# Four fused graph layers on eight cores: chains of dependent operations split into one call each, attention weights signalled per head, every engine's list in a new order

## The chip, the cores and the metric

The kernel runs on the 8 NeuronCores of one Trainium2 chip (two dies, cores 0 to 3 and 4 to 7). The cores do not talk to each other: each takes four of the 32 graphs, and all load the same weights. The metric is the device time of the slowest core in microseconds.

## The reference, cut to what matters

Each graph has 256 nodes with 128 features and a sparse weighted 256 x 256 adjacency matrix `adj`. Four layers follow each other, each on `h = relu(layernorm(x))`, each added to `x`:

```
L0: norm = (rowsum(adj)+1e-6)^-0.5;  f_hom = norm * (adj @ (norm * (h@theta)));  f_het = h@W_h
    gate = sigmoid(h@W_t + b_t);     x += elu(gate*f_hom + (1-gate)*f_het)
L1: xn = layernorm(h)*gamma+beta;    A_norm = s_out * adj * s_in  (inverse roots of the degrees)
    x += softplus(xn@W_self + (xn - A_norm@xn)@W_neigh)
L2: agg = epsilon*h + adj@h;         x += silu(rmsnorm(agg@W1 + b1)*w) @ W2 + b2
L3: f = h@fc_w + fc_b (8 heads);     logits = f@q + (f@k)^T, masked by -1e9*(1-adj), leaky_relu
    x += sigmoid(concat(softmax(logits) @ f) @ fp_w + fp_b + h)
```

## The kernel before, in words

A graph's nodes lie as two halves (`R = 2`) of 128 partitions. Graphs are numbered `p = 0..3` on a core. All tiles live in SBUF for the whole run; the only traffic after the loads is three 4 KB copies a graph (`keys`, from `qk_cols` to `key_rows`) and the output. The eight PSUM banks are `ps_s` (2), `ps_t`, `ps_o` and `ps_x` (4); graphs 0 and 1 have two banks each for layers 0 to 2, graphs 2 and 3 one each. The score of a pair of nodes in a head is `q_i + k_j`, so one product of the rows `qk_cols` with `key_rows` gives the scores of two heads, a *unit* (`UNITS = 4` a graph). Layer 3's output projection is folded into the head features, so that `attend` sums the eight heads of a graph in `ps_o`.

There is no loop at run time and no scheduler: for each engine a list of calls is written out by hand, such as `gate_mix(2)` or `exp(1, 3, 0)`, in one fixed order, and each call issues its instructions in the engine's queue behind waits on semaphores. An instruction that waits holds up everything behind it on its engine. The orders of the five lists decide how the four graphs overlap.

**Start.** SyncE issues the loads of `x_in` and `A` for graphs 0 to 3 (L266), then the small vectors and weights. ScalarE's own queue issues the three projection weights, `b_t` and `w_self` (`load_weights`, L465), then loads its table, copies `pick` into `key_rows` (`prep_rows`, L482) and computes `rstd` (L499). VectorE takes the moments (`stats0`, L968; `stats`, L932, is `bn_stats`, a wait, `bn_aggr`), normalises graphs 0 and 1 (`normed0`), and sums the rows of `A` (`row_sums`, L950, `degrees`, L954). TensorE runs 11 calls of `keep_warm` (L1378, two products each of the identity, whose result nobody reads), then `adj_transpose(0)`, `adj_transpose(1)` (L1431), `transpose0(0)`, six more `keep_warm` calls, `adj_transpose(2)`, `project(0, 0)`, `project(0, 1)` (L1442), and a few calls later `hop0(0)` (L1459), the first product with the adjacency matrix. `project(p, 0)` waits for all four loads of `i_proj`, `hop0` for `project_out`'s copies on ScalarE.

**Layers 0 to 2.** VectorE carries most of it: `hop0_evac`, `gate_mix`, `elu_min`, `elu_out`, `residual0`, `stats1`, `hop1_evac`, `softplus_part`, `z_low`, `square_terms`, `hid_evac`, `residual2`. ScalarE does the logarithm and exponential pairs (`gate_sigmoid`, `softplus`, `rms`, `rstd`), evacuates PSUM (`project_out`, `mix1_out`, `zt_evac`) and changes its table for `silu`. GpSimd (POOL) has `normed_rows` and parts of graphs 2 and 3, and `mask(p)` (L369), which turns `A` into the additive mask once its transpose is taken.

**Layer 3.** For a unit `n = 4 p + u`: TensorE `scores` (bank 0, 1); VectorE `row_minimum` (L1125, adds the mask and takes the minimum of the negated scores) and `leaky` (L1138); ScalarE four `exp` (L612), with the row sums; VectorE `reciprocal` (L1144); POOL `normalise` (L411), four products, one for each head and half, with one signal at their end; TensorE `turn_weights` for head `j = 0, 1` (L1601), ScalarE or VectorE `et_evac` (L623, L1153), TensorE `attend` (L1617). Units (3, 2) and (3, 3) are normalised on VectorE by `normalise_unit` (L1162). `features_bias(p)` on POOL (L400, L402) is a ReLU and a sum into `ZH`. Last, `final_in`, `final_sigmoid`, `final_out` and the store. The wait that the change halves is this one:

```
def turn_weights(p, u, j):
    n = UNITS * p + u
    if j == 0:
        pe.wait_ge(weights_ready, n + 1)
```

Of the kernel before, what the change touches and what calls it, by code (L numbers as in the profile page):

```python
# [14 lines left out]
def four_layer_gnn_kernel(nc, x, adj, theta, w_h, w_t, b_t, gamma, beta, w_self, w_neigh, epsilon,  # L15
# [4 lines left out]
    ALU = mybir.AluOpType  # L20
# [4 lines left out]
    P = 128  # L25
# [24 lines left out]
    C_ADJ, C_0, C_1, C_Z, C_3, C_QK = range(1, 7)  # L50
# [5 lines left out]
    with ctx:  # L56
# [263 lines left out]
        def _(pool):  # L320
# [58 lines left out]
            def gate_mix(p):  # L379

                pool.wait_ge(mix_ready[p], E_HOP)
                pool.wait_ge(gate_ready[p], 4)
                pool.tensor_tensor(mix[p][:, :, :], mix[p][:, :, :], gate[p], ALU.mult).then_inc(mix_ready[p], 1)  # L383
                pool.wait_ge(mix_ready[p], E_GATED)
                pool.tensor_tensor(mix[p][:, :, :], mix[p][:, :, :], het[p], ALU.add).then_inc(mix_ready[p], 1)
# [9 lines left out]

            def features_bias(p):

                pool.wait_ge(normed[p], N_3)
                pool.wait_ge(p_folded, 1)
                pool.tensor_scalar(ZH[p][:, :, :], xn[p][:, :, :], 0.0, 1.0, ALU.max, ALU.mult).then_inc(relu_ready, 1)  # L400
                pool.wait_ge(relu_ready, p + 1)
# [3 lines left out]
            def normalise(p, u):  # L405
# [3 lines left out]
                for k in range(4):  # L409
# [5 lines left out]
            mask(0)  # L415
            normed_rows(3, 0)
            normed_rows(2, 0)
            prep_w1()
            gate_mix(2)
            mask(1)  # L420
            prep_eps()
            add_epsilon(0)
            residual0(2)
            x_plus_b2(0)
            gate_mix(3)
            prep_zero()
            normed_rows(2, 1)
            residual0(3)
            normed_rows(3, 1)
            mask(3)  # L430
            add_epsilon(1)
            add_epsilon(2)
            residual1(2)
            normed_rows(2, 2)
            add_epsilon(3)
            residual1(3)
            x_plus_b2(2)
            mask(2)
            x_plus_b2(1)
            normed_rows(3, 2)  # L440
            features_bias(0)
            normalise(0, 0)
            normalise(0, 1)
            normed_rows(2, 3)
            x_plus_b2(3)
            normalise(0, 2)
            normed_rows(3, 3)
            normalise(0, 3)
            normalise(1, 0)
            normalise(1, 1)  # L450
            normalise(1, 2)
            normalise(1, 3)
            normalise(2, 0)
            features_bias(1)
            normalise(2, 1)
            features_bias(2)
            normalise(2, 2)
            normalise(2, 3)
            normalise(3, 0)
            features_bias(3)  # L460
            normalise(3, 1)

        @block.scalar
        def _(act):
            def load_weights():  # L465
                act.dma_start(w_proj[:, 0:D], theta).then_inc(i_proj, LOADED)
                act.dma_start(w_proj[:, D:2 * D], w_h).then_inc(i_proj, LOADED)
                act.dma_start(w_proj[:, 2 * D:3 * D], w_t).then_inc(i_proj, LOADED)
                act.wait_ge(p_const, 1)
                act.dma_start(bt_pad[0:1, :], b_t.rearrange("(a n) -> a n", a=1)).then_inc(i_proj, LOADED)  # L470
                act.dma_start(w_self_sb[:, :], w_self).then_inc(i_l1, LOADED)
# [21 lines left out]
            def degree_roots(p):  # L493
                act.wait_ge(degrees_ready[p], V_DEGREES)
                act.activation(degc[p][:, :], degc[p][:, :], ACT.Ln).then_inc(roots_ready[p], 1)
                act.wait_ge(roots_ready[p], 1)
                act.activation(scl[p][:, :], degc[p][:, :], ACT.Exp, scale=-0.5).then_inc(roots_ready[p], 1)

            def rstd(p, norm):  # L499
# [3 lines left out]
                act.activation(lv[p][:, :], mv[p][:, :, 1], ACT.Ln, bias=guard[:, 0:1]).then_inc(rstd_ready[p], 1)  # L503
# [93 lines left out]
            def project_out(p, r):  # L597

                act.wait_ge(product_ready[p], M_PROJECT + r + 1)
                if r == 0:  # L600
                    act.wait_ge(roots_ready[p], 2)
# [1265 lines left out]
```

## Time and profile before

| | |
|---|---|
| time, median of 3 runs (lowest, highest) | 151.75 us (151.1, 152.67) |
| profiled execution, its own time | 153.23 us |
| its span on the slowest core (core 6) | 151.4 us |
| spans of the eight cores | 146.8, 148.1, 149.5, 149.2, 149.2, 147.4, 151.4, 147.0 us |
| busy: PE, DVE, ACT, POOL | 87%, 78%, 78%, 48% of the span |

The table is of one profiled execution. The span runs from a core's first instruction to its last; PE is TensorE, DVE VectorE, ACT ScalarE, POOL GpSimd. Products are pipelined and their ends modelled, so PE's busy share flatters it. Idle time before an instruction is put down to the event that ended it; where an engine is not the bound, its idle time costs nothing. Unless a row says otherwise, times are of core 6, from the start of its span.

### The profile page before, as it was taken

Reading aid. Unit: us, or ns where it says so; the run is one execution under the profiler, and the core shown is the slowest. Engines: PE = TensorE matmul, PEld = TensorE weight load, DVE = VectorE, ACT = ScalarE, POOL = GpSimd, SP = SyncE. Lnnn points to the kernel's source line nnn. Section 1 sums busy time; section 2 is a strip of 40 time slices with the busy share of each in tenths; the row PEclk is TensorE's granted clock in tenths of the full one; section 3 lists DMA queues with packets and bytes.
Section 4 is the critical chain, followed back from the end, with each engine's and each line's share of the span. In section 5 each row is a group of like instructions: output and inputs, shape, how many; then the busy total and the mean of one; then the engine's idle time right before and its main releaser. Section 6 shows DMA issues by size and latency. Waiting matters only on the chain.

```text
span 151.4 us, 3074 instructions; the slowest of 8 cores (146.8 to 151.4 us)
## 1 busy us (share of the span) xinstructions
PE 131.0 (87%) x913; PEld 115.1 (76%) x921; DVE 118.0 (78%) x501; ACT 118.7 (78%) x344; POOL 72.8 (48%) x122
## 2 busy tenths in 40 slices
PE   5839995997969899879999979899999997997990
PEld 5739774787857778658698969797998886887990
DVE  2068299999998998789999968778975995974832
ACT  1734897997758995698989969979799997896731
POOL 2010632008863733891041396948419999892000
PEclk9975899999999999999999999999999999999999
DMA  4698920000000000000000000000000000000003
GB/s 133 136 286 174 242 56 2 4 0 0 0 0 4 2 0 0 3 2 6 0 0 5 4 0 0 1 7 0 3 0 2 6 0 0 0 4 0 9 26 104
DMA packets 6669, 4.63 MB, mean 31 GB/s; under 512 B 649, under 2 KB 6270, under 8 KB 6654
## 3 DMA queue, kind: packets, MB, share of 16 engines
q1 hardware_dynamic: 6076, 4.19, 10.9%
q10 hardware_dynamic: 578, 0.26, 0.7%
q8 instruction: 7, 0.11, 0.4%
q14 instruction: 8, 0.07, 0.1%
HBM read 3.88 MB, written 0.52 MB: 29 GB/s over the span
## 4 chain that ended last, share of the span: by engine, by line
DVE 25%; PE 25%; POOL 24%; ACT 9%; issue 8%; DMA 5%; SPq 1%; POOLq 0%; DVEq 0%; ACTq 0%
POOL S L411 14%; PE ps_o L1617 8%; DMA A<-adj_dram 5%; POOL xn L375 5%; PE ps_x L1365 4%; PE ps_t L1601 3%; DVE st L935 3%; PE ps_s L1365 3%; ACT S L612 2%; DVE xn L946 2%; POOL ZH L400 2%; POOL ZH L402 2%; DVE S L1138 2%; PE ps_o L1365 2%; DVE G L1075 2%
## 5 line engine op out<-in xcount | busy, mean ns | idle before, releaser
L411 POOL TENSOR_SCALAR S<-S,rc 128x256 f32<-128x256 f32 x56 | 31.8, 585 | 20.9 <-DVE rc L1144 20.8
L1617 PE MATMUL ps_o<-G,ET 128*128 128x128 f32 x256 | 33.6, 277 | 0.1
L612 ACT ACTIVATE S<-S,nm 128x256 f32<-128x256 f32 x64 | 31.8, 503 | 0.7 <-DVE S L1138 0.7
L1617 PEld LDWEIGHTS ps_o<-G,ET 128*128 128x128 f32 x256 | 31.4, 192 | 1.1 <-issue 0.6
L1125 DVE CUSTOM_DVE_ANT_0 S<-ps_s,A 128x256 f32<-128x256 f32 x64 | 23.9, 419 | 3.6 <-issue 3.5
L1138 DVE SCALAR_TENSOR_TENSOR S<-S 128x1024 f32<-128x1024 f32 x16 | 20.3, 1268 | 0.0
L623 ACT ACTIVATE ET<-ps_t 128x512 f32<-128x512 f32 x20 | 11.8, 591 | 6.6 <-PE ps_o L1617 4.9
L1601 PE MATMUL ps_t<-ident,S 128*128 128x128 f32 x80 | 12.4, 277 | 2.7 <-POOL S L411 2.5
L1365 PE MATMUL ps_o<-ident 128*128 128x128 f32 x62 | 12.3, 349 | 1.7 <-POOL ident L326 1.7
L1601 PEld LDWEIGHTS ps_t<-ident,S 128*128 128x128 f32 x80 | 9.2, 141 | 4.9 <-POOL S L411 3.9
L1365 PEld LDWEIGHTS ps_o<-ident 128*128 128x128 f32 x62 | 11.2, 262 | 1.7 <-POOL ident L326 1.7
L612 ACT ACTIVATION_READ_ACCUMULATOR S<-S,nm 128x1 f32 x64 | 12.5, 195 | 0.0
L1365 PE MATMUL ps_s<-key_rows,qk_cols 128*128 128x512 bf16 x24 | 9.0, 382 | 1.1 <-DMA key_rows<-qk_cols 0.9
L474 ACT ACT_TABLE_LOAD x4 | 5.1, 1283 | 3.2 <-issue 3.2
L1601 PE MATMUL ps_x<-ident,S 128*128 128x128 f32 x48 | 7.2, 273 | 0.1
L580 ACT ACTIVATE G<-ps_x 128x512 f32<-128x512 f32 x12 | 7.1, 590 | 0.0
L369 POOL TENSOR_SCALAR A<-A 128x512 f32<-128x512 f32 x4 | 2.5, 618 | 9.5 <-ACT AT L489 9.3
L1365 PE MATMUL ps_x<-y,AT 128*128 128x128 f32 x48 | 6.5, 279 | 0.4 <-ACT het_gate L604 0.3
L503 ACT ACTIVATE lv<-mv,ln_guard 128x2 f32<-128x2 f32 x12 | 3.5, 290 | 4.0 <-DVE mv L940 4.0
L383 POOL TENSOR_TENSOR mix<-mix,het_gate 128x256 f32<-128x256 f32 x2 | 1.5, 726 | 10.7 <-DVE mix L982 10.6
L1365 PEld LDWEIGHTS ps_x<-y,AT 128*128 128x128 f32 x48 | 5.9, 191 | 0.9 <-ACT y L602 0.8
L935 DVE BATCH_NORM_STATS2 st<-x_in 128x6 f32<-128x128 f32 x8 | 1.9, 278 | 6.0 <-DMA x_in<-x_dram 6.0
(261 smaller groups left out, 365.8 us busy)
## 6 DMA issues: line engine op xcount, KB each, us to landing
A<-adj_dram SPq DMA_DIRECT2D x4, 256.0 KB, 7.9
x_in<-x_dram SPq DMA_DIRECT2D x4, 128.0 KB, 7.3
w_sb<-L_gnn_W_dram SPq DMA_DIRECT2D x2, 256.0 KB, 6.0
G<-L_gnn_fc_w_dram SPq DMA_DIRECT2D x1, 512.0 KB, 7.8
G<-L_gnn_fp_w_dram SPq DMA_DIRECT2D x1, 512.0 KB, 8.9
out_dram<-x_in SPq DMA_DIRECT2D x4, 128.0 KB, 2.0
rmsw_rows<-L_gnn_rms_weight_dram SPq DMA_DIRECT2D x1, 256.0 KB, 7.8
key_rows<-qk_cols SPq DMA_DIRECT2D x12, 4.0 KB
```

What stands on the lines that cost most here:

```text
L375: last = pool.tensor_scalar(xn[p][:, r, :], src[:, r, :], mv[p][:, r, 0:1], rs[p][:, r:r + 1], ALU.subtract, ALU.mult)
L411: last = pool.tensor_scalar(weights, weights, rc[n % RING][:, k:k + 1], 1.0, ALU.mult, ALU.mult)
L474: act.preload_act_table_set("natural_log_exp_and_others")
L580: act.activation(G[p][:, k // 2, 4 * (k % 2):4 * (k % 2) + 4, :].rearrange("p h d -> p (h d)"), feature_banks[p][k % 2][:, :], ACT.Copy).t ...
L612: ins = act.activation(scores_, scores_, ACT.Exp, bias=nm[n % RING][:, k:k + 1], scale=-1.0, accum_out=sm[n % RING][:, k:k + 1])
L623: act.activation(ET[j][:, :, :].rearrange("p a n -> p (a n)"), turn_banks[p][j][:, :], ACT.Copy)\
L935: last = dve.bn_stats(st[p][:, r, :], src[:, r, :])
L1125: last = dve.tensor_tensor_reduce(S[n % RING][:, j, i, :], ps_s[i][:, j * N:(j + 1) * N], A[p][:, i, :], 1.0, 3e38, ALU.add, ALU.min, mx[n ...
L1138: dve.scalar_tensor_tensor(out=flat, in0=flat, scalar=SLOPE, in1=flat, op0=ALU.mult, op1=ALU.min)\
L1365: return pe.matmul(dst, left, right, start=start, stop=stop)
L1601: last = pe.transpose(turn_banks[p][j][:, m * N + i * P:m * N + (i + 1) * P], S[n % RING][:, j, i, m * P:(m + 1) * P], ident[:, :])
L1617: last = pe.matmul(ps_o[:, i * D:(i + 1) * D], ET[j][:, m, i * P:(i + 1) * P], G[p][:, m, h, :], start=(h == 0 and i == 0 and m == 0), sto ...
```

## The change

No arithmetic is changed, and each engine issues the same work. Three things are different.

1. Calls that held several dependent operations are cut: on ScalarE `load_weights`, `degree_roots`, `rstd`, `gate_sigmoid`, `mix1_out`, `softplus`, `zt_evac`, `rms`, `silu`, `project_out`; on VectorE `prep_pick`, `prep_b1`, `prep_logits`, `prep_w1`, `prep_qk_split`, all `stats`, `degree_masks`, `gate_mix`, `residual2`, `split_logits`; on POOL `gate_mix` and `features_bias`. In the order of a list another call can stand between the pieces.
2. The weights are normalised and signalled per head, on POOL and on VectorE, and `turn_weights` waits for its own head.
3. All five lists but SyncE's have a new order. `keep_warm` is called 31 times in both; at the start 9 times instead of 11.

`zt_evac` and `zt_rows` now signal one after the other, and the constant `C_Z` for which `z_low` waits moves up by one. `project(p, 1)` of graphs 2 and 3 waits for one semaphore more.

```diff
-            def normalise(p, u):
+            def normalise(p, u, j):
                 n = UNITS * p + u
                 pool.wait_ge(recip_ready, n + 1)
-                for k in range(4):
+                for k in (2 * j, 2 * j + 1):
                     weights = S[n % RING][:, k // 2, k % 2, :]
                     last = pool.tensor_scalar(weights, weights, rc[n % RING][:, k:k + 1], 1.0, ALU.mult, ALU.mult)
                 last.then_inc(weights_ready, 1)
...
             def turn_weights(p, u, j):
                 n = UNITS * p + u
-                if j == 0:
-                    pe.wait_ge(weights_ready, n + 1)
+                pe.wait_ge(weights_ready, 2 * n + j + 1)
...
-            def features_bias(p):
+            def features_relu(p):
+                pool.wait_ge(normed[p], N_3)
+                pool.tensor_scalar(ZH[p][:, :, :], xn[p][:, :, :], 0.0, 1.0, ALU.max, ALU.mult).then_inc(relu_ready, 1)
+
+            def features_bias(p):
...
             def zt_evac(p):
                 act.wait_ge(product_ready[p], M_NEIGHBOUR)
-                act.activation(zt_high[p][:, :], layer_banks[p][0][:, 0:R * P], ACT.Copy)
+                act.activation(zt_high[p][:, :], layer_banks[p][0][:, 0:R * P], ACT.Copy).then_inc(columns_ready[p], 1)
+
+            def zt_rows(p):
+                act.wait_ge(product_ready[p], M_NEIGHBOUR)
                 act.activation(zt[p][:, :], layer_banks[p][0][:, 0:R * P], ACT.Copy).then_inc(columns_ready[p], 1)
```

The heads of the lists, before and after, cut to the stretch up to `hop0(0)` and what follows it:

```
PE before: keep_warm(11) adj_transpose(0) adj_transpose(1) transpose0(0) keep_warm(5) keep_warm(1) adj_transpose(2)
  project(0,0) project(0,1) prep_short transpose0(1) adj_transpose(3) hop0(0) project(1,0) ...
PE after: 9 x keep_warm(1) adj_transpose(0) transpose0(0) keep_warm(1) project(0,0) project(0,1) adj_transpose(1)
  keep_warm(1) adj_transpose(2) hop0(0) adj_transpose(3) prep_short transpose0(1) ...
DVE before: prep_pick prep_guards stats0(0) stats0(1) normed0(0) row_sums(0) degrees(0) stats0(2) stats0(3) row_sums(1)
  normed0(1) row_sums(3) gate_clamp(0) degrees(1) row_sums(2) prep_short hop0_evac(0) ...
DVE after: prep_pick stats0(0) prep_guards aggregate0(0) normed0(0) row_sums(0) stats0(1) degrees(0) aggregate0(1)
  row_sums(1) stats0(2) degree_masks(0) aggregate0(2) gate_clamp(0) normed0(1) stats0(3) row_sums(2) hop0_evac(0)
  degrees(2) gate_mul(0) aggregate0(3) gate_add(0) degrees(1) elu_min(0) row_sums(3) elu_out(0) ...
ACT before: load_weights table_log_exp prep_rows(0) rstd(0,0) rstd(1,0) adj_evac(0) adj_evac(1) relu_ht0(0)
  degree_roots(0) ...
ACT after: load_theta load_w_h prep_rows(0) load_w_t table_log_exp log_var(0,0) rstd(0,0) load_b_t adj_evac(0)
  relu_ht0(0) degree_logs(0) log_var(1,0) load_w_self rstd(1,0) degree_roots(0) project_rows(0,0) ...
```

POOL's list in the attention stage, and ScalarE's around unit (1, 3):

```
POOL before: ... normed_rows(3,2) features_bias(0) normalise(0,0) normalise(0,1) normed_rows(2,3) x_plus_b2(3)
  normalise(0,2) normed_rows(3,3) normalise(0,3) (1,0) (1,1) (1,2) (1,3) (2,0) features_bias(1) normalise(2,1)
  features_bias(2) normalise(2,2) (2,3) (3,0) features_bias(3) normalise(3,1)
POOL after, (p,u) for the two calls of a unit: ... features_relu(0) normed_rows(3,2) (0,0) (0,1) features_bias(0)
  x_plus_b2(3) mask(1) normed_rows(2,3) (0,2) normed_rows(3,3) features_relu(1) (0,3) (1,0) (1,1) mask(3) (1,2) (1,3)
  (2,0) features_bias(1) features_relu(2) features_bias(2) (2,1) features_relu(3) (2,2) (2,3) features_bias(3)
  (3,0) (3,1)
ACT before: ... exp(1,3,0) et_evac(1,0,1) cols_evac(3) g_evac(2,1) et_evac(1,1,0) exp(1,3,1) exp(2,0,0)
  et_evac(1,1,1) exp(2,0,2) exp(2,0,1) exp(1,3,2) g_evac(2,2) exp(1,3,3) ...
ACT after: ... exp(1,3,0) g_evac(2,1) cols_evac(3) et_evac(1,1,0) exp(1,3,1) et_evac(1,1,1) exp(1,3,2) exp(2,0,0)
  exp(1,3,3) ...
```

## Rows read from the trace of the kernel before

**Rows 1.** Spans of the cores and mean granted TensorE clock.

```profile
core 0: 146.8 us, clock 1.000
core 6: 151.4 us, clock 0.977
```

**Rows 2.** Timeline (start us, us, what), `hop0(0)` on cores 0 and 6.

```profile
13.03 1.16 PE L1365 MATMUL ps_s<-y,AT 128*128 128x128 f32 x8
18.12 1.06 PE L1365 MATMUL ps_s<-y,AT 128*128 128x128 f32 x8
```

**Rows 3.** Timeline, `adj_transpose(1)` on cores 0 and 6, idle time before it.

```profile
7.75 0.66 PE L1431 MATMUL ps_x<-ident,A 128*128 128x128 f32 x4 [0.54 <-DMA A<-adj_dram]
10.11 1.11 PE L1431 MATMUL ps_x<-ident,A 128*128 128x128 f32 x4 [2.81 <-DMA A<-adj_dram]
```

**Rows 4.** Busy us by stage: PE, PEld, DVE, ACT, POOL; granted clock, DMA, GB/s.

```profile
10.00:18.00 8.00, 7.89 (x36) 6.95 (x37) 4.16 (x17) 5.08 (x25) 2.16 (x3) 0.63 0.94 231
18.00:44.00 26.00, 22.20 (x153) 18.81 (x151) 24.96 (x110) 21.57 (x65) 10.92 (x22) 1.00 0.07 16
44.00:66.00 22.00, 18.21 (x124) 15.62 (x125) 19.61 (x84) 17.85 (x46) 12.95 (x20) 1.00 0.01 2
113.00:137.50 24.50, 22.19 (x171) 19.51 (x172) 19.13 (x80) 22.31 (x72) 23.45 (x34) 1.00 0.01 2
137.50:151.40 13.90, 10.16 (x88) 9.73 (x87) 6.56 (x18) 5.41 (x13) 0.00 (x0) 1.00 0.13 38
```

**Rows 5.** ScalarE's and VectorE's start (timeline); loads and stores, us to landing.

```profile
3.17 1.28 ACT L474 ACT_TABLE_LOAD   x1 [3.17 <-issue]
4.46 1.91 ACT L482 ACTIVATE key_rows<-pick 128x2048 bf16<-128x2048 f32 x1
6.59 0.20 ACT L505 ACTIVATE rs<-lv 128x2 f32<-128x2 f32 x1
9.39 0.57 DVE L946 TENSOR_SCALAR xn<-x_in,mv,rs 128x128 f32<-128x128 f32 x2
...
A<-adj_dram SPq DMA_DIRECT2D x4, 256.0 KB, 7.9
w_self_sb<-L_gnn_W_self_dram ACTq DMA_DIRECT2D x1, 64.0 KB, 7.1
out_dram<-x_in SPq DMA_DIRECT2D x4, 128.0 KB, 2.0
```

**Rows 6.** Timeline: warm-up, projections of graph 1, VectorE's `row_sums(3)` and `degrees(1)`.

```profile
1.65 4.66 PE L1365 MATMUL ps_o<-ident 128*128 128x128 f32 x22 [1.65 <-POOL ident L326]
19.01 0.81 PE L1365 MATMUL ps_x<-w_proj,ht 128*128 128x384 f32 x2
19.88 0.81 PE L1365 MATMUL ps_x<-w_proj,ht 128*128 128x384 f32 x2
...
13.88 0.68 DVE L952 TENSOR_REDUCE sums<-A 128x2 f32<-128x512 f32 x1
18.28 0.33 DVE L957 TENSOR_SCALAR degc<-sums 128x2 f32<-128x2 f32 x1
```

**Rows 7.** POOL and VectorE around the moved calls; exponentials; waits (us, times, longest).

```profile
51.59 0.62 POOL L369 TENSOR_SCALAR A<-A 128x512 f32<-128x512 f32 x1
87.36 2.61 POOL L375 TENSOR_SCALAR xn<-XH,mv,rs 128x128 f32<-128x128 f32 x2 [2.89 <-ACT rs L505]
113.07 4.74 POOL L411 TENSOR_SCALAR S<-S,rc 128x256 f32<-128x256 f32 x8 [5.47 <-DVE rc L1144]
117.79 1.06 POOL L400 TENSOR_SCALAR ZH<-xn 128x256 f32<-128x256 f32 x1
...
90.76 0.42 DVE L1082 TENSOR_TENSOR XH<-ps_x,mix 128x256 f32<-128x256 f32 x1 [1.21 <-POOL mix L362]
...
L612 ACT ACTIVATE S<-S,nm 128x256 f32<-128x256 f32 x64 | 31.8, 503 | 0.7 <-DVE S L1138 0.7
...
PE ps_t L1601 <- POOL S L411: 2.5, 3, 1.3
```

More of the change, by code:

```diff
@@ L428, in _ @@
             residual0(3)
+            prep_zero()
+            mask(2)
             normed_rows(3, 1)
-            mask(3)
[L431 to L453, printed above, removed]
+            mask(0)
+            add_epsilon(2)
+            x_plus_b2(0)
+            add_epsilon(1)
+            residual1(2)
+            x_plus_b2(2)
+            normed_rows(2, 2)
+            residual1(3)
+            x_plus_b2(1)
+            add_epsilon(3)
@@ new lines, in _ @@
+            features_relu(0)
+            normed_rows(3, 2)
+            normalise(0, 0, 0)
+            normalise(0, 0, 1)
+            normalise(0, 1, 0)
+            normalise(0, 1, 1)
+            features_bias(0)
+            x_plus_b2(3)
+            mask(1)
+            normed_rows(2, 3)
+            normalise(0, 2, 0)
+            normalise(0, 2, 1)
+            normed_rows(3, 3)
+            features_relu(1)
+            normalise(0, 3, 0)
+            normalise(0, 3, 1)
+            normalise(1, 0, 0)
@@ L1186, in _ @@
+            hop0_evac(0)
+            degrees(2)
+            gate_mul(0)
+            aggregate0(3)
+            gate_add(0)
+            degrees(1)
+            elu_min(0)
             row_sums(3)
-            gate_clamp(0)
-            degrees(1)
-            row_sums(2)
+            elu_out(0)
+            degree_signs(0)
+            degree_masks(2)
+            residual0(0)
             prep_short()
-            hop0_evac(0)
-            gate_mix(0)
-            degree_masks(1)
-            elu_min(0)
@@ L1216, in _ @@
-            hop1_evac(0)
+            stats1(0)
+            degree_signs(2)
+            aggregate1(0)
+            gate_clamp(1)
+            centre1(0)
+            centred_stats(0)
+            centred_aggregate(0)
+            variance1(0)
+            prep_l1()
+            hop0_evac(1)
+            normed1(0)
+            gate_mul(1)
+            gate_clamp(2)
+            gate_add(1)
+            prep_w1()
+            elu_min(1)
+            prep_w1_low()
+            hop0_evac(2)
+            elu_out(1)
```

848 lines of the change are left out of this document (509 added, 339 removed).

## The prediction

> **What bounds the kernel now.** I read the spans of the cores first. All eight run the same program on graphs of the same size, yet core 0 needs 146.8 us and core 6 151.4 [rows 1]. So I looked in TensorE's order of time for the point where they part. `hop0(0)`, the first product with the adjacency matrix of graph 0, starts at 13.03 and at 18.12 us [rows 2]. Span minus this start is 133.8 and 133.3 us; the other six cores give 133.2 to 134.0. The execution is thus a **head**, which differs from core to core by 5 us, and a **body** of 133.5 us, which does not.
>
> What makes the head long stands one step earlier: `adj_transpose(1)` is second in TensorE's list and waits for graph 1's matrix, 0.54 us on core 0 and 2.81 us on core 6 [rows 3], although nothing of graph 0 needs it. On core 6 the granted clock is 0.63 in the mean of 10 to 18 us [rows 4], the engine having idled before it: part of that stretch is at 1.2 GHz, the rest at 2.4.
>
> Busy times by stage show what holds the body [rows 4]. VectorE is busy 24.96 of 26.00 us from 18 to 44, and 19.61 of 22.00 from 44 to 66. From 113 to 137.5 four engines are crowded: PE 22.19, ACT 22.31, POOL 23.45 of 24.50. After 137.5 only TensorE's 10.16 of 13.90 matter.
>
> The profiled execution took 153.23 us, its slowest core 151.4; 1.83 us lie around the span. The median of the runs, 151.75, is 1.5 us lower. By the split above that is a slowest core whose `hop0(0)` starts at about 16.6 instead of 18.1 (an estimate: 151.75 - 1.83 - 133.3).
>
> **The change, part by part.**
>
> *Head, TensorE.* Its list becomes nine warm-up calls, `adj_transpose(0)`, `transpose0(0)`, one warm-up call, both projections of graph 0, and only then graphs 1 and 2 and `hop0(0)`. `normed0(0)`, at 9.39 us now because `stats0(1)` stands in front and waits for the load of graph 1 [rows 5], moves ahead of it. It then needs only `rstd(0, 0)`, which ends at about 6.8 today and 6.1 afterwards. Graph 0's transposed rows can be out of PSUM at 8.4: the transposes end at 7.3, and two evacuations and the ReLU are 1.1 us of ScalarE.
>
> *Head, ScalarE's queue.* Here the change adds a wait. The fourth load that `project(0, 0)` waits for, `b_t`, was issued at 2.16; it now stands behind `prep_rows(0)` (1.91 us), the table load (1.28) and `rstd(0, 0)` [rows 5], so issued at 1.7 + 1.9 + 0.5 + 1.3 + 0.5 = 5.9 and ended at 6.4. Its landing is not shown. From below, the output stores land in 2.0 us, in a quiet stretch; from above, `w_self` on the same queue took 7.1 [rows 5]. So 8.4 to 13.5. It is one small packet, but it stands behind the 64 KB of `W_t` and in the full traffic of the inputs, nearer to the second row in place and to the first in size; I take 10.0. `w_self` itself is issued last, near 10, and is needed by `prep_l1` only, behind the whole LayerNorm of graph 0: nothing.
>
> *Head, the sum.* Two projections of 0.87 us at the higher clock (19.01 to 19.88, [rows 6]), two groups of transposes of 0.44 and a warm-up call of 0.2 make 2.8 us; at the lower clock, where the same product takes 0.21 us instead of 0.11, nearly twice that, 4.7 with what the weight loads hide. `hop0(0)` starts at 12.8 or 14.7; I take 14.0 on the slowest core, nearer to the second, as the engine will have idled just before. Against 18.1 in the profile that is -4.1; against the 16.6 of the median, -2.6. Graph 2's matrix is issued at 3.27 and lands in about 7.9 [rows 5], 11.2, in time.
>
> *Work moved into the body.* VectorE is the bound right behind `hop0(0)`, and its list now has `row_sums(3)` (0.68), `aggregate0(3)`, `degrees(1)` (0.33, [rows 6]) and `prep_short` behind `hop0_evac(0)` instead of ahead of it: +1.2 us. Bounds: 0.0 if it fills the 3.4 us that VectorE idles from 18 to 66, 1.5 if every instruction also moves what follows.
>
> *Splitting the chains* (LayerNorm, gate, ELU, softplus, RMS, logits). No instruction is added; between two dependent ones another graph's work can now stand. The longest idle times in the chains are short, so I price it at 0 +/- 1 us. One split gives nothing: `z_low` still waits for both copies of the hop product, the second now further back.
>
> *POOL's list.* The masks of graphs 1 and 3 move from the first half into the attention stage. `x_plus_b2(3)` comes before `normed_rows(2, 3)`: the 2.89 us that POOL waits there [rows 7] take the bias and the sum, and one mask of 0.62, and VectorE's wait of 1.21 us for that sum goes. Little else waits at that point, so about half of that wait: -0.5.
>
> *The crowded stage.* POOL begins its run of normalising at 113.07, after 5.47 us of idling for a reciprocal that waits for the fourth exponential of unit (1, 3) [rows 7]. In ScalarE's new list three calls fewer stand before it, 0.50 us each [rows 7]: -1.5. `features_relu(1)`, 1.06 us, leaves POOL's run: -1.1. And with two signals a unit, the transposes of the first head start after two of the four products (1.8 to 2.9 us for four): of the 2.5 us that the transposes wait for POOL [rows 7] perhaps half goes. These do not add: the stage cannot get shorter than its next engine, and PE and ACT have 2.3 and 2.2 us free. I take -1.5, with 0 and -2.3 as ends. What is late next is ScalarE's exponentials.
>
> *The tail.* The last weights, `normalise_unit`, are signalled by halves on VectorE, but TensorE does not idle there between 137.3 and 147.7: it hides that. If it ran ahead, 0.6 us of products would lie open. 0.
>
> **Sum** against the profiled execution: 153.23 - 4.1 + 1.2 - 0.5 - 1.5 = 148.3. Against the median: 151.75 - 2.6 + 1.2 - 2.0 = 148.4.
>
> **The rivals.**
>
> *Given back in the body.* VectorE bounds 18 to 66 and nothing in the change takes work from it. For it: 44.6 of 48 us busy. Against: the spans follow `hop0(0)` one to one, so an earlier start has so far always reached the end. With no gain from POOL's list: 150.4; with 0.9 more lost between graphs 1 and 3, 151.3.
>
> *The clock stays low.* Twenty-two warm-up products take 4.66 us on core 6, 0.21 each, while the eight of `hop0(0)` take 0.11 each (18.12 to 19.01, [rows 2, 6]): the engine begins at the lower level. Today warm-up products run until 6.3. Eighteen end at 5.5, and the engine then idles until the matrix lands, and again until `b_t` does; on core 6 the clock fell behind an idle time of 2.81 us [rows 3, 4]. If the whole front of graph 0 and its hop run low, 14.7 and 0.9 for the hop, +1.6 on the forecast: 150.0. The Trainium skill says it in TensorE: Matmul & The Clock Gate, section "What's actually happening": "the default state is throttled, and activity releases the throttle"; by that rule fewer warm-up calls and a hole behind them speak against this change. The fall on core 6 agrees.
>
> *Slower: `b_t` is late.* All eight cores wait for it where today only some wait for graph 1. If it lands like `w_self`, at 13.5, into a slow engine, `hop0(0)` starts at 13.5 + 4.7 = 18.2 everywhere, and without gains in the body the time is 18.2 + 133.5 + 1.2 + 1.8 = 154.7. It decides from a start of 16.7 on (18.7 if the body gains its 2.0). Against it: a packet of 0.5 KB need not wait for 128 others.
>
> **How the numbers follow.** 1% of this kernel is 1.5 us, about what can be told from no change: below 150.2 is faster, above 153.3 slower. The forecast, 146.8 to 150.2, gets 0.46, and a better case (start at 12.8, the crowded stage down to its next engine, near 145.4) 0.10. "Given back" gets 0.20, of which 0.05 lies below 150.2 and 0.02 above 153.3; the clock, about evenly on both sides of 150.2, 0.11, of which 0.05 below; `b_t` 0.13, of which 0.10 above 153.3. Together faster 0.66, same 0.22, slower 0.12. The range runs from 145.4 to 152.2: above it lie most of the late `b_t`, below it some of the better case.
>
> **What would show it.** `hop0(0)` near 14 us on every core, and spans within 2 us of each other, show the head right; span minus that start near 131.5, the body. POOL should start its long run about 1.5 us earlier relative to `hop0(0)`, and the waits of the transposes for POOL fall to about 1 us. The forecast is wrong if TensorE sits idle before `project(0, 0)` past 11 us, if the body is above 133.5, or if new waits of VectorE or ScalarE appear between 18 and 66.

## The result, and the profile after

The changed kernel takes 142.94 us (median of four runs, 142.68 to 143.62) beside 151.55 us (151.1 to 152.67) for the kernel before in the same series. The ratio is 0.943, with a 95% interval of 0.937 to 0.949. Forecast were 148.4 us and a range down to 145.4, so the gain is about two and a half times the one forecast. Ratios leave out slow executions, most of them with a lower clock on one die, so a ratio can differ a little from the quotient of two medians.

The prediction split the execution at the start of `hop0(0)` into a head and a body. The same split of the profile after, first the spans, then the start of `hop0(0)` on cores 0 and 6 in the timeline (start, duration, what):

```profile
core 0: 140.7 us, clock 0.976
core 1: 139.2 us, clock 1.000
core 6: 140.0 us, clock 0.970
core 7: 140.9 us, clock 0.972
...
16.37 1.06 PE L1590 MATMUL ps_s<-y,AT 128*128 128x128 f32 x8
15.93 1.06 PE L1590 MATMUL ps_s<-y,AT 128*128 128x128 f32 x8
```

The spans are now within 1.7 us of each other, against 4.6 between cores 0 and 6 in [rows 1]. `hop0(0)` starts at 14.9 to 16.6 us, where it started at 13.03 to 18.12 [rows 2]. The median of the eight cores went from 14.9 to 16.0: the head became even, not short. The body is 124.0 to 124.4 us on every core, against 133.2 to 134.0. **All of the gain, 9.3 us, is in the body**, for which the forecast had 0.8.

The body in three parts, on core 6: `hop0(0)` to the first scores (the layers), from there to the first `attend`, from there to the end. Columns as in [rows 4]. Of the kernel before:

```profile
18.12:65.94 47.82, 40.23 (x274) 34.25 (x274) 44.41 (x193) 39.24 (x111) 23.68 (x41) 1.00 0.04 9
65.94:81.36 15.42, 15.00 (x96) 12.43 (x97) 15.18 (x61) 14.35 (x37) 4.55 (x8) 1.00 0.01 2
81.36:151.40 70.04, 62.45 (x485) 56.46 (x489) 51.83 (x216) 55.88 (x169) 41.33 (x63) 1.00 0.03 9
```

Of the changed kernel:

```profile
15.93:60.32 44.39, 42.55 (x296) 37.11 (x296) 41.80 (x197) 38.58 (x120) 24.68 (x43) 1.00 0.04 11
60.32:72.21 11.89, 11.37 (x71) 9.21 (x71) 11.68 (x56) 11.24 (x31) 3.40 (x6) 1.00 0.01 2
72.21:140.00 67.79, 63.74 (x507) 59.02 (x511) 53.79 (x222) 58.26 (x175) 43.87 (x66) 0.99 0.04 10
```

The layers are 3.4 us shorter, and from the first scores to the end 5.8. The marks do not enclose quite the same work: `head_features(0, 0)`, three products and some 0.7 us of TensorE, stands behind the first scores in the old order and ahead of them in the new one. In the layers TensorE is not idle for 7.6 us any more but for 1.8, which looks as if it were the bound; VectorE is at 93 and 94%. The experiments have to say which of the two it is.

The waits that the change was about (longest first, us in total, times, longest), on core 6:

```profile
POOL S L415 <- DVE rc L1308: 16.2, 8, 6.0
PE ps_s L1590 <- DMA bt_pad<-L_gnn_b_t_dram: 2.6, 1, 2.6
ACT ET L677 <- PE ps_t L1826: 1.3, 3, 0.8
```

TensorE's wait for the weights, 2.5 us in [rows 7], is gone from the list; its wait for `b_t` is new.

### The profile page after: what moved, and what is told of

It is laid out like the page before. It is cut to its first block, busy times and chain, and to the rows that moved or that the text cites. A ratio compares the mean times of both kernels' runs of the same rounds, so it can differ in the third digit from the quotient of the medians.

```text
span 140.9 us, 3105 instructions; the slowest of 8 cores (139.2 to 140.9 us)
## 1 busy us (share of the span) xinstructions
PE 130.0 (92%) x921; PEld 115.0 (82%) x921; DVE 112.4 (80%) x501; ACT 117.4 (83%) x345; POOL 73.0 (52%) x122
## 3 DMA queue, kind: packets, MB, share of 16 engines
q1 hardware_dynamic: 6076, 4.19, 12.5%
## 4 chain that ended last, share of the span: by engine, by line
PE 72%; DVE 11%; ACT 9%; DMA 3%; issue 2%; ACTq 1%; DVEq 0%
PE ps_o L1842 20%; PE ps_x L1590 20%; PE ps_s L1590 12%; PE ps_t L1826 6%; PE ps_x L1826 4%; PE ps_o L1590 3%; DMA bt_pad<-L_gnn_b_t_dram 3%; ACT key_rows L514 3%; PE ps_x L1594 2%; PE ps_x L1656 2%; PE ps_x L1768 1%; PE ps_t L1590 1%; DVE st L1064 1%; ACT L615 1%; ACT L506 1%
## 5 line engine op out<-in xcount | busy, mean ns | idle before, releaser
L415 POOL TENSOR_SCALAR S<-S,rc 128x256 f32<-128x256 f32 x56 | 31.3, 577 | 16.3 <-DVE rc L1308 16.3
L1842 PEld LDWEIGHTS ps_o<-G,ET 128*128 128x128 f32 x256 | 32.0, 192 | 0.8
L666 ACT ACTIVATION_READ_ACCUMULATOR S<-S,nm 128x1 f32 x64 | 12.7, 198 | 0.0
L375 POOL TENSOR_SCALAR xn<-x_in,mv,rs 128x128 f32<-128x128 f32 x4 | 3.4, 856 | 16.9 <-ACT rs L541 16.9
L1826 PE MATMUL ps_t<-ident,S 128*128 128x128 f32 x80 | 12.1, 273 | 0.0
L1590 PEld LDWEIGHTS ps_o<-ident 128*128 128x128 f32 x62 | 10.4, 236 | 1.7 <-POOL ident L326 1.7
L1590 PE MATMUL ps_s<-key_rows,qk_cols 128*128 128x512 bf16 x32 | 11.2, 382 | 0.0
L1590 PEld LDWEIGHTS ps_x<-w_sb,G 128*128 128x128 f32 x48 | 5.6, 192 | 0.7 <-issue 0.7
L1590 PE MATMUL ps_x<-w_high,zt_high 128*128 128x512 f32 x12 | 6.0, 499 | 0.0
L1590 PE MATMUL ps_x<-w_sb,G 128*128 128x128 f32 x48 | 5.8, 276 | 0.2 <-ACT G L620 0.2
L1826 PEld LDWEIGHTS ps_x<-ident,S 128*128 128x128 f32 x48 | 5.7, 142 | 0.1
```

What stands on the lines that cost most here:

```text
L375: last = pool.tensor_scalar(xn[p][:, r, :], src[:, r, :], mv[p][:, r, 0:1], rs[p][:, r:r + 1], ALU.subtract, ALU.mult)
L415: last = pool.tensor_scalar(weights, weights, rc[n % RING][:, k:k + 1], 1.0, ALU.mult, ALU.mult)
L666: ins = act.activation(scores_, scores_, ACT.Exp, bias=nm[n % RING][:, k:k + 1], scale=-1.0, accum_out=sm[n % RING][:, k:k + 1])
L1590: return pe.matmul(dst, left, right, start=start, stop=stop)
L1826: last = pe.transpose(turn_banks[p][j][:, m * N + i * P:m * N + (i + 1) * P], S[n % RING][:, j, i, m * P:(m + 1) * P], ident[:, :])
L1842: last = pe.matmul(ps_o[:, i * D:(i + 1) * D], ET[j][:, m, i * P:(i + 1) * P], G[p][:, m, h, :], start=(h == 0 and i == 0 and m == 0), sto ...
```

## The experiments

I give a body as the median of the eight cores of the one profiled execution. Where the body should be equal it came out within 0.3 us (124.1 to 124.3 in three kernels with the new order, 133.5 and 133.6 in two with the old one), though single cores can lie 1.5 us off (132.6 to 135.2 in `split_unit`). The kernels with added work and `new_pool_list` were executed once. Theory A was that the order fills TensorE's idle time; the rivals were the per-head signals, VectorE, and one stage alone.

**Which part of the change.** Five kernels combine old and new order, and one and two signals a unit. "Old order" is that of before, with the split calls one behind the other. In the mixtures one order holds up to the first `scores`, and what is left comes in the other.

`split_only`: the new functions, old order.

```
 every engine's list: normalise(0, 0, 0), normalise(0, 0, 1), ...   # order of before
 turn_weights: pe.wait_ge(weights_ready, 2 * n + j + 1)             # per head, as after
```

> The new functions (chains split into one call each, weights signalled per head), every list in the order of before. Theory A (the gain is the order: TensorE was idle 11.9 us between its first hop0 product and the end, is idle 2.6 us after, and the difference of 9.3 us is the gain): nothing to speak of comes back, 150.6 to 151.8 us, body (span less the start of the first hop0 product) 132.5 to 134. Theory B (split chains and per-head signals give the gain, since turn_weights no longer waits for a whole unit): 143 to 146 us.

148.67 us, ratio 0.979 (0.970 to 0.987), body 131.1. Not theory A's "nothing", and not theory B's whole gain: 2.4 us of 9.3 in the body.

`split_unit`: the same with one signal a unit.

```
-                pe.wait_ge(weights_ready, 2 * n + j + 1)
+                pe.wait_ge(weights_ready, 2 * n + 2)
```

> The chains split as in the change, every list in the order of before, and each turn_weights waiting for both heads of its unit: the splitting alone. The kernel with the per-head wait and this order has a body (span less the start of the first hop0 product) of 130.9 to 132.3 us against 133.2 to 134.0 before, all of it behind the first attend. Theory A1 (per-head signals are the whole of it): body 133.2 to 134.0, time 150.5 to 152 us. Rival A2 (the split calls and their own signals are): body 131 to 132, time 148 to 149.5 us.

150.83 us, ratio 0.998 (0.995 to 1.001), body 133.6, as before the change. Splitting the chains gives nothing by itself; the 2.4 us are the signals'. TensorE's waits for the weights (the group of its transposes: busy, mean ns, idle before and what ended it), `split_unit` on core 6:

```profile
L1826 PE MATMUL ps_t<-ident,S 128*128 128x128 f32 x80 | 12.4, 277 | 2.7 <-POOL S L415 2.5
```

and `split_only` on core 6:

```profile
L1826 PE MATMUL ps_t<-ident,S 128*128 128x128 f32 x80 | 12.2, 275 | 0.6 <-POOL S L415 0.4
```

`unit_signal`: the changed kernel with the wait of `split_unit`, that is new order with one signal.

```
-                pe.wait_ge(weights_ready, 2 * n + j + 1)
+                pe.wait_ge(weights_ready, 2 * n + 2)
```

> The changed kernel, but each turn_weights waits for both heads of its unit, as before the change. Theory A: the new order leaves slack of a head's normalising (some 1.5 us) in front of most turns, 142.8 to 143.8 us. Theory B (per-head signals are what lets TensorE start its transposes early): 145 us or more.

147.16 us, ratio 0.974 (0.965 to 0.983), body 128.2: theory A, by which the new order leaves slack in front of most turns, was wrong. In the new order the signals are worth 4.0 us, more than in the old one. Without them TensorE waits again:

```profile
L1826 PE MATMUL ps_t<-ident,S 128*128 128x128 f32 x80 | 12.5, 280 | 2.5 <-POOL S L415 1.5 <-DVE S L1326 0.8
```

`early_new`: new order up to the first scores, old behind. `late_new`: the reverse.

```
 PE:   87 calls in one order | the rest in the other
 DVE: 134, ACT: 128, POOL: 28 or 29
```

> Lists in the new order up to the first scores, in the old order of what is left from there. Theory A: TensorE's idle time goes in both stages, 3.4 us up to the first scores and 5.9 us behind it, so this one has the first part alone: 147.0 to 148.5 us. Rival C (VectorE bound the layers and was relieved there, the stage behind it only follows): most of the gain, 143 to 145.5 us. Rival D (the attention stage's order gives all): 150.5 to 151.8 us.

> Lists in the old order up to the first scores, in the new order of what is left from there. Theory A: 5.9 us of the gain, 145.0 to 146.5 us. Rival C: little, 149 to 151 us. Rival D: all of the gain, 142.5 to 144 us.

146.76 us (ratio 0.970, 0.964 to 0.977), body 127.5, and 144.47 us (0.954, 0.945 to 0.962), body 127.7 (two cores at 128.8 and 128.9, the others at 127.4 to 127.8). Each order takes about the same from 131.1, 3.6 and 3.4 us, and 131.1 - 3.6 - 3.4 is within 0.1 of the changed kernel's 124.2. With the signals in place the two orders add: **signals 2.4, order of the layers 3.6, order of the attention stage 3.4**. Signals and order do not add in this way. Taken last, the signals are worth 4.0 (`unit_signal`), and without them both orders together are worth 5.4 (133.6 to 128.2) and not 6.9.

`new_pool_list`: `split_only` with POOL's list alone in the new order.

```
 POOL: -mask(0), normed_rows(3, 0), normed_rows(2, 0), prep_w1, ...
 POOL: +normed_rows(2, 0), normed_rows(3, 0), prep_w1, gate_mul(2), ...
```

> The new functions in before's order, with POOL's list alone in the new order. VectorE's operations that meet POOL's lasted 4.4 us too long in the old order's layers, 3.3 in the new. If POOL's list sets these meetings: VectorE's busy time in the layers 43 to 44 instead of 44.6 us, and the stage 0.5 to 1.5 us shorter than 48.1. If it takes the lists together: 47.8 to 48.6, nothing. The attention stage as in the old order, 82.9 us.

Body 128.2, 2.9 us of the order's 6.9 from this one list. On core 6 the layers fell from 48.06 to 47.12 us, with VectorE's busy time down from 44.57 to 43.58, and the stage behind them from 82.9 to 81.1, where I had expected nothing. What the other lists give by themselves was not tried.

**Which engine bounds the layers.** `no_warm`: the changed kernel without the 20 calls of `keep_warm(1)` behind `hop0(0)`, two products each. `tensor_load`: with 20 more such calls. `vector_load`: with 20 copies more on VectorE. `vector_load_old`: these in the old order.

```
 no_warm:      hop0(0), ..., - keep_warm(1)  (20 times)
 tensor_load:  hop0(0), ..., + keep_warm(1)  (20 times) ..., scores(0, 0, 0)
 vector_load:  hop0_evac(0), ..., + dve.tensor_copy(extra_out[:, k, :], ident[:, :])  (20 times)
```

> The changed kernel without the 20 warm-up products behind the first hop0 product. If TensorE is the bound and they stand in its way, each takes its 0.22 to 0.25 us with it: 4 to 5 us less, 138 to 139 us. If they only fill idle time: 142.4 to 143.4 us, TensorE's idle time in the layers up by 4 us and more. If they hold the clock: part of the stretch at the 1.2 GHz level and 145 us or more.

> The changed kernel with 20 extra warm-up products of 0.22 to 0.25 us spread between the first hop0 product and the first scores. Theory V: TensorE has, with its 20 warm-up products there, 6 us of room, some of it in the wrong places: 0.5 to 2 us longer, body 124.8 to 126.3. Theory T: 4.4 to 5 us longer, body 128.6 to 129.2.

> The changed kernel with 20 extra VectorE copies (ident, 128x128, some 0.2 us each by the cast of the same size at 0.22) spread between the first hop0 eviction and the first row minimum; nothing uses them. Start of hop0 to first scores is 44.4 to 44.7 us in the changed kernel. Theory V (VectorE bounds the layers, as taking out 20 warm-up products there gave nothing): that stage 3 to 4.5 us longer, body 127 to 129. Theory T (TensorE bounds them): under 1 us.

> The new functions in before's order, with 20 extra VectorE copies in the layers. In the new order they lengthened the layers by 2.3 us. If VectorE bounds the layers in the old order as well (busy 44.6 of 48.1 us): 2 to 3.5 us, first hop to first scores 50.1 to 51.6. If the old order's layers were held by waits between engines, with room on VectorE: under 1.5 us, 48.1 to 49.5.

Without the warm-up products the body stays at 124.1 to 124.3 on the four cores whose clock held, and is 125.2 to 125.3 on the other four (0.96 to 0.98 from 18 to 60 us, where the first four have 1.00); the time is 144.43 us. TensorE is then idle for 5.3 us of the layers instead of 1.7. So they take nothing, and guard the clock. The layers of `tensor_load`, core 6:

```profile
17.31:62.95 45.64, 44.96 (x336) 41.33 (x335) 42.41 (x198) 39.23 (x120) 25.22 (x43) 1.00 0.08 19
```

and of `vector_load`, core 6:

```profile
16.55:63.42 46.87, 43.48 (x296) 37.08 (x295) 45.11 (x218) 38.68 (x122) 25.12 (x42) 1.00 0.05 15
```

The added work is nearly alike by its rows: 40 products at 0.11 us, 20 copies at 0.22 (their median; some beside POOL's rows last up to 1.6), 4.4 us each. On TensorE it costs 1.0 us of body (125.2), the rest going into idle time and waits; on VectorE 2.3 (126.5), for 2.7 us more of busy time in the median of the cores and 3.3 on core 6. In the old order the same copies also cost 2.3 (133.4; layers 50.5 for 48.1). **Of these two VectorE bounds the layers, before and after**, and theory A falls there. Of the 5.8 us of idle time that TensorE lost in them, 3.4 are the shorter layers. The rest is filled, with six more warm-up calls (1.3 us), which look like work, with `head_features(0, 0)` (0.7) and with preparations that had stood ahead of `hop0(0)`. ScalarE, busy 38.6 of 44.4 us, was not loaded in this way, so what part of the bound lies in chains that pass through it is open.

**What the order took from VectorE.** It was busy 44.41 us in the layers before and 41.80 after, although `row_sums(3)` and some small preparations have come in. The two rows in which this is easiest to see, of the kernel before, core 6:

```profile
22.35 1.52 DVE L1007 TENSOR_TENSOR X<-x_in,mix 128x256 f32<-128x256 f32 x1
22.32 1.27 POOL L347 TENSOR_TENSOR w_sb<-w_sb,rmsw_rows 128x512 f32<-128x512 f32 x1 [2.61 <-PE ps_t L1392]
```

and of the changed kernel, core 6:

```profile
20.05 0.42 DVE L1145 TENSOR_TENSOR X<-x_in,mix 128x256 f32<-128x256 f32 x1
21.98 1.27 POOL L347 TENSOR_TENSOR w_sb<-w_sb,rmsw_rows 128x512 f32<-128x512 f32 x1 [0.92 <-PE ps_t L1617]
```

VectorE's sum started 0.03 us behind POOL's product and lasted until that had ended and 0.3 us more; alone it takes 0.42. The Trainium skill has this in SBUF — State Buffer, section "SBUF: two separate sides": VectorE and GpSimd share a pair of ports as an exclusive lock, and a VectorE operation with two SBUF inputs is held up by a GpSimd operation that reads SBUF; this case's 1.52 us beside 1.27 agrees. Counted over the layers on core 6, as each VectorE row less the shortest row of its tiles and form in ten of the profiles, the excess is 8.3 us before, 8.9 in `split_only` and 6.6 after; of this, rows that lie beside one of POOL's have 6.3, 7.0 and 5.5. So fewer such meetings are worth 0.9 to 1.5 us at most. The same count shows a second thing. All rows together last 56.2 us before and 55.5 after, hardly less, as the shortest rows of what came in add 1.1. But neighbouring rows overlap each other by 13.3 us instead of 11.6 (12.0 in `split_only`): a row begins before the one ahead of it has ended, at 172 places instead of 140. That would fit the change, where another graph's operation stands between two dependent ones, and it is 1.7 us. No run separates the two parts, which also touch each other, so what VectorE's shorter busy time is made of is read from rows and not shown by an experiment.

`pool_load` makes meetings on purpose: 15 additions on POOL where it was idle, which nothing waits for.

```
 POOL: prep_w1(), + pool.tensor_tensor(extra_out[:, k, :], ident[:, :], ident[:, :], ALU.add)  (9 times)
 POOL: gate_add(2), + the same (6 times)
```

> The changed kernel with 15 extra POOL additions (ident+ident, 128x128, some 0.37 us each by the addition's neighbour of that size) in two stretches in which POOL is idle, 9 behind w_sb's product and 6 behind gate_add(2): 5.5 us of work that nothing waits for. Theory P (VectorE's two-input and 32-bit copy operations are held up while POOL runs, so part of what the new order gained in the layers is fewer such meetings): VectorE's operations beside them last 0.3 to 1.1 us longer each, its busy time up by 2 to 4 us, and the body by 1.5 to 4, to 125.7 to 128.2. Rival (POOL in its idle time costs nothing): body 124.0 to 124.5.

Body 125.9, 1.7 us more, for VectorE's busy time up by 1.8 on core 6 and 1.3 in the median. POOL itself is not late by them: behind both groups of additions it still idles, 1.4 us for ScalarE and 1.6 for VectorE. The layers on core 6:

```profile
16.28:62.28 46.00, 43.28 (x297) 37.00 (x295) 43.63 (x198) 38.38 (x121) 31.02 (x57) 1.00 0.06 14
```

Most of VectorE's operations beside the additions last 0.2 us longer each, 0.41 to 0.63 for a `gate_mul`, less than I expected. POOL's idle time is not free to use here.

**Which engine bounds attention.** `tensor_attention`: the last transpose of each of the 32 turns done three times instead of once, 64 more. `tensor_attention_old`: the same in the old order.

```
+                for _ in range(2):
+                    last = pe.transpose(turn_banks[p][j][:, N + P:2 * N], S[n % RING][:, j, 1, P:2 * P], ident[:, :])
                 last.then_inc(weights_turned, 1)
```

> The changed kernel with two of the four transposes' last one repeated in each of the 32 turns: 64 more transposes, 0.15 us each by the 80 that take 12.1 us. Theory T2 (TensorE bounds the attention stage, where it is idle 0.6 us before the last attend's tail): 64 x 0.15 = 9.6 us longer, 150 to 153 us. Rival E (ScalarE or VectorE bound it, busy 58.3 and 53.8 of 67.8 us): 2 to 5 us longer, 145 to 148 us.

> The new functions in before's order, with 64 more transposes in the 32 turns. In the new order they cost 6.7 us, one for one. If TensorE had gaps in the old order which the new one fills, they cost less here, 3.5 to 5.5 us over the body of 131.0 to 132.3: 134.5 to 137. If TensorE bounds the stage in the old order as much as in the new and the gain is elsewhere: 6.5 to 7 us, body 137.7 to 139.

In the new order the body is 130.7, 6.5 us more for 64 transposes, and from the first scores to the end TensorE's busy time is up by as much, from 75.8 to 82.3 (the median of the cores; core 6's trace of the changed kernel lacks eight products). The 9.6 us were my error: 80 transposes take 12.1 us busy in a pipeline with others, an added one 0.10. The stretch from the first `attend` on, core 6:

```profile
74.81:149.10 74.29, 70.55 (x575) 65.84 (x573) 54.20 (x222) 58.94 (x175) 42.25 (x66) 0.99 0.03 9
```

So TensorE bounds this stage now. Its rows agree: between the first scores and its last product it is idle for 0.3 us (4.0 before the change, 1.9 in `split_only`), and 3.7 us behind that product are the same in every kernel. The added transposes also stand ahead of each turn's signal and so lengthen the chains; that nothing of TensorE's idle time was left to fill speaks for its capacity. In the old order the transposes cost 5.4 us (136.5). Its gaps took up 1.1 us of them, a third of the 3.4 that the order gave. POOL's list alone gives 1.8 to 2.0 in this stage, with TensorE's own list unchanged.

The rows name much of the 3.4. In `split_only`, core 7:

```profile
61.32 0.60 PE L1590 MATMUL ps_s<-key_rows,qk_cols 128*128 128x512 bf16 x2 [0.75 <-DMA key_rows<-qk_cols]
85.58 0.44 PE L1594 MATMUL ps_x<-ident,xn 128*128 128x128 f32 x2 [0.87 <-POOL xn L375]
```

and in `late_new`, core 7:

```profile
60.28 0.40 PE L1590 MATMUL ps_t<-w_high,zt_high 128*128 128x512 f32 x1
61.18 0.60 PE L1590 MATMUL ps_s<-key_rows,qk_cols 128*128 128x512 bf16 x2
```

The wait of 0.75 us for the copy of the keys is filled with `head_features(0, 0)`, which takes 0.7 us out of the stage behind. The waits of 0.87 us for POOL's normalised rows and 0.4 for its weights are gone, and with the short ones around them TensorE's idle time falls by 1.6. That is 2.3 of 3.3 us from the first scores to the end. In what is left, 1.0 us, TensorE is busy for less time with the same products, and no row says why.

**The head.** `old_head`: the old order up to `hop0(0)`, the new one behind. `loads_first`: the changed kernel with the loads of `w_t` and `b_t` ahead of `prep_rows(0)`. `warm_only`: with 12 calls of `keep_warm(1)` more behind `transpose0(0)`. `loads_warm`: `loads_first` with eight such calls more. `mixed_head`: `old_head` with the adjacencies of graphs 1 and 2 behind graph 0's projections.

```
 loads_first, ACT:  load_theta, load_w_h, + load_w_t, + load_b_t, prep_rows(0), - load_w_t, ..., - load_b_t
 warm_only, PE:     transpose0(0), + keep_warm(1) x12, keep_warm(1), project(0, 0)
 loads_warm, PE:    adj_transpose(0), + keep_warm(1) x7, transpose0(0), + keep_warm(1), keep_warm(1), project(0, 0)
 mixed_head, PE:    project(0, 1), + adj_transpose(1), + adj_transpose(2); ACT: project_rows(0, 1), + adj_evac(1), + adj_evac(2)
```

> The changed kernel with ScalarE issuing the loads of w_t and b_t ahead of the row preparation, as before the change. TensorE waited 1.7 to 3.5 us for b_t in the head of the changed kernel. Theory H3 (that wait is the head's last one): hop0 starts at 13 to 14.5 us, time 140 to 141.5 us. Rival H4 (the activity that follows, or the rows themselves, come as late, and the low clock stays): start 15.5 to 16.5, time 142.4 to 143.4 us.

> The changed kernel with its lists in before's order up to the first hop0 product (more warm-up products, weight loads ahead of the rows, both statistics first), in the new order of what is left. Theory H1 (the new head costs time: it starts hop0 at 14.9 to 16.6 us, the old one at 13.0 to 15.5 on most cores): start 13.2 to 15.5, body 124.2 or a little more as fewer calls precede it, time 140.5 to 142 us, ahead of the changed kernel. Rival H2 (the old head's wait for graph 1's matrix sets its slowest core, at 18 us in the profile of before): 143.5 to 145 us.

> The changed kernel with 12 more warm-up products (2.7 us) behind graph 0's row transposes, in the 2.6 to 3.5 us in which TensorE waits for b_t; the loads stay where they are. Theory K: the projections run at the high clock, 2 us instead of 4.2: start of hop0 13.0 to 14.6, time 140.6 to 141.8 us. Rival (the wait for b_t is the whole delay, the clock costs nothing that other engines don't hide): start 14.9 to 16.6 as before, 142.4 to 143.4 us.

> The changed kernel with the loads of w_t and b_t ahead of the row preparation, and eight more warm-up products: seven behind graph 0's adjacency transposes, where TensorE was idle 1.6 us before the normalised rows, and one behind the rows' transposes. With the loads first but without these, the granted clock was 0.50 to 0.52 from 10 to 12 us on cores 0, 2 and 6, and hop0 started at 13.9 to 14.7, on the one core without a fall at 12.5. Theory K (the rest of the head is the clock): clock 1.0 to 14 us, start 12.3 to 13.2 on all cores, body 124.0 to 124.3, time 138.8 to 140 us. Rival (the rows' preparation sets the start): start 13.5 to 14.5, 140.6 to 141.8 us.

> The changed kernel behind the first hop0; ahead of it the old head (17 warm-up products, weights' loads first, both statistics first), but with graph 1's adjacency transposed behind graph 0's projections. The old head started hop0 at 13.1 to 13.9 on six cores and at 15.3 and 15.7 on two. Theory H5 (those two waited for graph 1's matrix): start 13.0 to 14 on all, spans 136.6 to 137.7, time 139 to 139.8 us. Rival H6 (they are late by what the loads bring, b_t or the rows): 140.5 to 141.3 us.

| kernel | us | ratio to before (95%) | start of `hop0(0)`, median (range) | body |
|---|---|---|---|---|
| changed | 142.94 | 0.943 (0.937 to 0.949) | 16.0 (14.9 to 16.6) | 124.2 |
| `loads_first` | 141.45 | 0.937 (0.933 to 0.941) | 14.1 (12.5 to 14.7) | 124.1 |
| `old_head` | 140.93 | 0.933 (0.930 to 0.936) | 13.4 (13.1 to 15.7) | 123.6 |
| `warm_only` | 141.37 | 0.927 (0.923 to 0.931) | 14.6 (13.6 to 15.7) | 124.5 |
| `loads_warm` | 140.80 | 0.923 (0.918 to 0.927) | 12.5 (12.5 to 14.6) | 124.3 |
| `mixed_head` | 142.23 | 0.940 (0.933 to 0.947) | 13.6 (13.0 to 16.1) | 124.9 |

The five were timed in three series, beside a kernel before of 151.01, 151.96 and 152.85 us, so the ratios are to be compared. **The new order of the head, from which most of the forecast's gain was to come, costs time**: with the old head and everything behind it new (`old_head`), the kernel is faster. TensorE's head in the changed kernel, core 6, timeline, and then the stretch from 10 to 14 us:

```profile
7.46 0.44 PE L1594 MATMUL ps_s<-ident,xn 128*128 128x128 f32 x2 [0.54 <-DVE xn L1077]
10.67 1.65 PE L1590 MATMUL ps_s<-w_proj,ht 128*128 128x384 f32 x2 [2.55 <-DMA bt_pad<-L_gnn_b_t_dram]
12.54 1.48 PE L1590 MATMUL ps_s<-w_proj,ht 128*128 128x384 f32 x2
...
10.00:12.00 2.00, 1.33 (x2) 0.83 (x3) 0.00 (x0) 0.00 (x0) 0.00 (x0) 0.50 1.06 272
12.00:14.00 2.00, 2.00 (x6) 1.27 (x5) 0.00 (x0) 0.64 (x2) 0.00 (x0) 0.50 0.93 232
```

and in `loads_warm`, core 6:

```profile
7.05 1.73 PE L1590 MATMUL ps_o<-ident 128*128 128x128 f32 x14
9.58 0.88 PE L1590 MATMUL ps_s<-w_proj,ht 128*128 128x384 f32 x2
10.52 0.81 PE L1590 MATMUL ps_s<-w_proj,ht 128*128 128x384 f32 x2
12.48 1.06 PE L1590 MATMUL ps_s<-y,AT 128*128 128x128 f32 x8
...
10.00:12.00 2.00, 2.00 (x14) 1.60 (x13) 1.05 (x7) 1.49 (x7) 0.00 (x0) 1.00 0.88 219
```

The new order brings the rows of graph 0 earlier (7.46 us on all cores, 8.4 to 10.0 in `old_head`) and then lets TensorE idle until `b_t` has landed, at 10.3 to 11.6. Behind that idle time the granted clock of core 6 is 0.50, the 1.2 GHz level, and a projection's products take 1.5 us instead of 0.81. They take 1.3 to 1.5 us on all eight cores, also on cores 1 and 5, whose recorded clock is 1.00 throughout; so a clock of 1.00 in the record does not prove the pace. Loads first take away the wait but not all of the idle time in front of the rows (0.9 to 2.5 us), and on seven cores the projections still run at the slow pace, wholly or in part; with warm-up products in the hole too, `hop0(0)` starts at 12.5 to 12.7 on seven cores, 3.5 us earlier than in the changed kernel. On the eighth, core 4, the same 14 products take 3.20 us instead of 1.73 and the transposes ahead of them 1.12 instead of 0.66, the slow pace again at a recorded clock of 1.00. Why it began there is not shown. That core sets the span, 138.8; the theory's "12.3 to 13.2 on all" missed it. `warm_only` shows the clock's part by itself: `project(0, 0)` starts at 11.6 us in the median of the cores, later than the 11.0 of the changed kernel, and yet `hop0(0)` starts 1.5 us earlier. `mixed_head` refuted H5: three cores start at 14.4 to 16.1, since `normed0(0)` still stood behind the statistics of graph 1, and on two of them TensorE waited over 2.2 us for it, with 12 warm-up products then taking over 2.6 us instead of 1.50. Its body is also 0.7 us longer than the changed kernel's and 1.3 longer than that of `old_head`.

`loads_warm` beats both kernels: its interval lies wholly below that of the changed one.

## Why the prediction was wrong, step by step

The step that failed is the body: VectorE's work was taken as fixed ("nothing in the change takes work from it"), and the crowded stage was priced at -1.5 and capped at -2.3 by the time in which TensorE was not busy. The sum had a head of -2.6 and a body of -0.8 against the median; it came out at about +0.7 and -9.3 (the first an estimate, from medians 8.6 us apart). That the head did not give its -2.6 made the miss smaller: with the head as forecast, the time would have been some 3 us lower still (an estimate, 2.6 + 0.7).

- **Head, the size and the sign.** The mechanism was right: even spans, a new wait for `b_t`, the engine idle before it. But the slowest start was 16.6 instead of 14.0, the same as the prediction had worked out for the kernel before, and the forecast's own sign of error, TensorE idle before `project(0, 0)` past 11 us, came on four cores. Both numbers in it were too low. `b_t` was taken to land at 10.0, and came at 10.3 to 11.6; and 14.0 was a middle between a head at the higher and the lower clock, while on most cores the front ran nearly all at the lower. The rival "the clock stays low" had the right place and 14.7; together with the late landing it gives 15.7 (11.0, about the middle of the landings, plus the 4.7 at the lower clock) for the 16.0 measured. I had priced the two mechanisms as alternatives, though the wait for `b_t` is what makes the engine idle.
- **The bound.** VectorE in the layers was read rightly from [rows 4] and holds under test. What failed is the next sentence, in the rivals: "nothing in the change takes work from it". An engine's busy time is not fixed by its list. On core 6 it fell by 2.6 us, as its operations met POOL's less often and overlapped each other more, and its waits by 0.8.
- **Moved work, +1.2.** It is there, inside its bounds of 0.0 and 1.5: in `old_head`, where this work stands ahead of `hop0(0)` again, VectorE is busy 1.3 us less in the layers and the body is 0.7 us shorter, 123.6 for 124.2. Calls of other engines moved with it, so the 0.7 are not VectorE's alone.
- **Splitting, 0.** Right by itself: 133.6 for 133.5 (`split_unit`).
- **POOL's list, -0.5.** It is -2.9 alone, 0.9 in the layers and 2.0 behind them. I had priced the wait of one place, and neither the operations that POOL's moved masks and biases stop running into nor TensorE's waits for POOL's rows and weights.
- **Crowded stage, -1.5, end -2.3.** The signals alone give 2.4 in the old order and 4.0 in the new. The wait fell from 2.5 us to 0.4, not by half. The term's real fault was its frame: I looked at 24.5 us of a stage of 85.5, and capped the gain by the 2.3 us that TensorE was not busy there. From the first scores to the end TensorE was idle 8.0 us before and 4.6 after on core 6, 3.7 of each behind its last product, and its busy time fell by 2.3 besides, 0.7 of it with `head_features(0, 0)`. POOL's long run starts 87.2 us behind `hop0(0)` instead of 95.0, where I had said 1.5 earlier.
- **Tail, 0.** Not tested by itself. With one signal a unit, in `unit_signal`, TensorE waits 0.8 us for VectorE's weights, so the new order does seem to use the halves that I priced at nothing.
- **What would show it.** "Span minus that start near 131.5" was the test of the body, and failed by 7.3 us; the waits of the transposes for POOL, foreseen at 1 us, are gone.

## What to carry over

When all engines' lists are reordered, don't price it by single waits: cut the execution at a few marks that all versions share, see which calls have crossed a mark, and ask of each piece how far it is from its fullest engine's busy time, and whether that time holds operations longer than their like. Test the bound by adding work to one engine at a time; warm-up products and stretched operations both hide room. An idle hole of TensorE ahead of a chain was paid twice here, by the wait and by the clock behind it, so issue such a chain's loads early and fill the hole that is left.

## What the hardware did that I had not expected

- Fifteen additions on an idle POOL, 6.3 us that nothing needed, made the kernel's body 1.7 us longer, through VectorE.
- Twenty calls of two warm-up products taken out of the layers saved nothing; put in once more, they cost 1.0 us. Taken out, the clock fell in the layers on half of the cores.
- Products ran at half the pace on some cores while the record of the granted clock said 1.00: 1.49 us for a projection's two instead of 0.81 on cores 1 and 5 of the changed kernel.
- A load of 0.5 KB, issued at 6.6 us in the full traffic of the inputs, took 4.3 us to land (the chain of waits of core 7), and 5.0 on core 0.
